# Recurrent layer: products taken from the projection bank, layer-norm scaling on ScalarE, and another order in the prologue

## What was changed

The bonus product (r times u times k) and the low part of v (v minus its rounded high part) read r and v from the PSUM bank, where they read the SBUF copies before. The copies are still made. The bank is therefore released by DVE (`ru`) and no longer by ACT (`r`), and the projections of v and r for chunk 1 go to the other bank. The layer-norm scaling becomes `rstd * x + (-mean * rstd)` on ACT, with two more small GpSimd instructions to form the bias, and the copy of the first column of the shifted tile goes from DVE to ACT, in both layer norms. Two entries of the slot table move. In the prologue the centring of W_v goes ahead of the hidden projection of sequence 0, and the norm, turn and shift of sequence 1 go between the projections of sequence 0.

```diff
         XB, PB, KB, VBK, AB = banks[0:2], banks[2:4], banks[4], banks[5:7], banks[7]
+        VRB = (PB[1], PB[0], PB[1], PB[1])
...
         def sp_x(sp, b):
             if later(b):
-                sp.wait_ge(X_DVE.sem, X_DVE.count(b - 1, "prev"))
+                sp.wait_ge(X_ACT.sem, X_ACT.count(b - 1, "prev"))
...
+        def x_act_norm(act, b):
+            act.wait_ge(X_POOL.sem, X_POOL.count(b, "nmr"))
+            for j in range(TJ):
+                last = act.activation(x_t[:, j, :], x_t[:, j, :], ACT.Identity, bias=nmr[:, j:j + 1], scale=rstd[:, j:j + 1])
+            last.then_inc(X_ACT.sem, 1)
+
         def x_act1(act, b):
             if later(b):
                 act.wait_ge(X_DVE.sem, X_DVE.count(b - 1, "shift"))
             if later(b):
                 act.wait_ge(X_POOL.sem, X_POOL.count(b - 1, f"x5{NG - 1}b"))
+            act.activation(xn[:, :, 0], pr1[:, :], ACT.Copy).then_inc(X_ACT.sem, 1)
...
-        def x_dve_norm(dve, b):
-            dve.wait_ge(X_POOL.sem, X_POOL.count(b, "rstd"))
-            dve.wait_ge(X_DVE.sem, X_DVE.count(b, "mean"))
-            for j in range(TJ):
-                last = dve.tensor_scalar(x_t[:, j, :], x_t[:, j, :], mv[:, j, 0:1], rstd[:, j:j + 1],
-                                         ALU.subtract, ALU.mult)
-            last.then_inc(X_DVE.sem, 1)
-
         def x_dve_shift(dve, b):
             if later(b):
                 dve.wait_ge(X_POOL.sem, X_POOL.count(b - 1, f"x5{NG - 1}b"))
-            dve.tensor_copy(xn[:, :, 0], pr1[:, :]).then_inc(X_DVE.sem, 1)
             dve.wait_ge(X_ACT.sem, X_ACT.count(b, "xn3"))
-            dve.wait_ge(X_DVE.sem, X_DVE.count(b, "prev"))
             dve.tensor_tensor(sx[:, :, :], xn[:, :, 0:T], xn[:, :, 1:T + 1], ALU.subtract).then_inc(X_DVE.sem, 1)
...
             pool.wait_ge(X_DVE.sem, X_DVE.count(b, "mean"))
             alone(pool, passed)
             pool.tensor_scalar(ve[:, :], mv[:, :, 1], 1.0, EPS, ALU.mult, ALU.add).then_inc(X_POOL.sem, 1)
+            pool.tensor_scalar(nmr[:, :], mv[:, :, 0], -1.0, 0.0, ALU.mult, ALU.add).then_inc(X_POOL.sem, 1)
             pool.wait_ge(X_POOL.sem, X_POOL.count(b, "eps"))
             pool.tensor_tensor(rstd[:, :], ve[:, :], mhalf[:, :], ALU.pow).then_inc(X_POOL.sem, 1)
+            pool.wait_ge(X_POOL.sem, X_POOL.count(b, "rstd"))
+            pool.tensor_tensor(nmr[:, :], nmr[:, :], rstd[:, :], ALU.mult).then_inc(X_POOL.sem, 1)
 
...
             else:
-                pe.wait_ge(P_ACT.sem, P_ACT.count(b, f"k{c - 1}"))
+                if c == EC - 1:
+                    pe.wait_ge(P_DVE.sem, P_DVE.count(b, "ru1"))
+                else:
+                    pe.wait_ge(P_ACT.sem, P_ACT.count(b, f"k{c - 1}"))
             pe.matmul(PB[0][:, T:2 * T], d2[:, c * 128:(c + 1) * 128], dh[:, :], start=True, stop=True)
...
             if u:
                 if c == 0:
                     pe.wait_ge(X_POOL.sem, X_POOL.count(b, f"x5{GR}b"))
-                project(pe, PB[1], 1, WR, GR, c).then_inc(P_PE.sem, 1)
+                project(pe, VRB[c], 1, WR, GR, c).then_inc(P_PE.sem, 1)
                 return
-            if c:
-                pe.wait_ge(P_ACT.sem, P_ACT.count(b, f"r{c - 1}"))
+            if c == 0:
+                pe.wait_ge(X_POOL.sem, X_POOL.count(b, f"x5{GV}b"))
+                if later(b):
+                    pe.wait_ge(G_DVE.sem, G_DVE.count(b - 1, "gb"))
+                else:
+                    pe.wait_ge(centred, 1 + EC)
+            elif c == 1:
+                pe.wait_ge(P_ACT.sem, P_ACT.count(b, "k2"))
             else:
-                pe.wait_ge(X_POOL.sem, X_POOL.count(b, f"x5{GV}b"))
-                if later(b):
-                    pe.wait_ge(G_DVE.sem, G_DVE.count(b - 1, "gb"))
-            project(pe, PB[1], 0, WV, GV, c)
+                pe.wait_ge(P_DVE.sem, P_DVE.count(b, f"ru{0 if c == 2 else 2}"))
+            project(pe, VRB[c], 0, WV, GV, c)
...
-            act.activation(v_[:, c, :], PB[1][:, 0:T], ACT.Copy).then_inc(P_ACT.sem, 1)
+            act.activation(v_[:, c, :], VRB[c][:, 0:T], ACT.Copy).then_inc(P_ACT.sem, 1)
             if c or later(b):
                 act.wait_ge(v_in, 128 * (EC * b + c))
-            act.activation(vhi[:, :], PB[1][:, 0:T], ACT.Copy).then_inc(P_ACT.sem, 1)
-            act.activation(r_[:, par, c, :], PB[1][:, T:2 * T], ACT.Copy).then_inc(P_ACT.sem, 1)
+            act.activation(vhi[:, :], VRB[c][:, 0:T], ACT.Copy).then_inc(P_ACT.sem, 1)
+            act.activation(r_[:, par, c, :], VRB[c][:, T:2 * T], ACT.Copy).then_inc(P_ACT.sem, 1)
 
         def p_dve(dve, b, par, c):
 
-            dve.wait_ge(P_ACT.sem, P_ACT.count(b, f"vhi{c}"))
-            dve.tensor_tensor(vlo[:, :], v_[:, c, :], vhi[:, :].bitcast(F32), ALU.subtract)\
-               .then_inc(P_DVE.sem, 1)
             dve.wait_ge(P_ACT.sem, P_ACT.count(b, f"r{c}"))
+            dve.tensor_tensor(vlo[:, :], VRB[c][:, 0:T], vhi[:, :].bitcast(F32), ALU.subtract).then_inc(P_DVE.sem, 1)
             if later(b):
                 dve.wait_ge(SO_PE.sem, SO_PE.count(b - 1, f"o{2 * c}"))
-            dve.scalar_tensor_tensor(zv[:, c, :], r_[:, par, c, :], vcol("bonus", c), k_[:, par, c, :], ALU.mult, ALU.mult)\
+            dve.scalar_tensor_tensor(zv[:, c, :], VRB[c][:, T:2 * T], vcol("bonus", c), k_[:, par, c, :], ALU.mult, ALU.mult)\
...
-            pe.wait_ge(P_ACT.sem, P_ACT.count(b, f"{'kr'[h]}{EC - 1}"))
-            if h == 0:
+            if h:
+                pe.wait_ge(P_DVE.sem, P_DVE.count(b, f"ru{EC - 1}"))
+            else:
+                pe.wait_ge(P_ACT.sem, P_ACT.count(b, f"k{EC - 1}"))
                 pe.wait_ge(X_POOL.sem, X_POOL.count(b, f"x5{GG}b"))
...
+        def k_act_norm(act, b):
+            act.wait_ge(K_POOL.sem, K_POOL.count(b, "nmr"))
+            if later(b):
+                act.wait_ge(K_PE.sem, K_PE.count(b - 1, "fv1"))
+            for j in range(TJ):
+                last = act.activation(xl[:, j, :], x1[:, j, :], ACT.Identity, bias=nmr2[:, j:j + 1], scale=rstd2[:, j:j + 1])
+            last.then_inc(K_ACT.sem, 1)
+
         def k_act1(act, b, h):
             if h == 0:
                 if later(b):
                     act.wait_ge(K_DVE.sem, K_DVE.count(b - 1, "xr"))
+                act.activation(xn2[:, :, 0], pr2[:, :], ACT.Copy).then_inc(K_ACT.sem, 1)
...
-            12: [("P_zk", 1, 0), ("k_norm", -1)], 13: [("X_mix", 1, 3), ("P_zk", 1, 1)], 14: [("P_zk", 1, 2)],
+            12: [("P_zk", 1, 0)], 13: [("X_mix", 1, 3), ("P_zk", 1, 1)], 14: [("P_zk", 1, 2), ("k_norm", -1)],
             15: [("k_turn", -1, 0)], 16: [("X_mix", 1, 4), ("k_turn", -1, 1), ("P_vr", 1, 0, 0), ("k_shift", -1)],
             17: [("P_vr", 1, 0, 1), ("P_low", 1, 0), ("P_shift", 1, 0), ("k_xk", -1), ("k_xr", -1)], 18: [("P_vr", 1, 1, 0)],
             19: [("P_vr", 1, 1, 1), ("P_low", 1, 1), ("P_shift", 1, 1)], 20: [("fk", -1, 0, 0), ("s0c", 1)], 21: [("fk", -1, 0, 1)],
-            22: [("fk", -1, 1, 0), ("X_stat", 2)], 23: [("fk", -1, 1, 1)], 24: [("fr", -1, 0, 0), ("X_norm", 2)],
-            25: [("fr", -1, 0, 1)], 26: [("fr", -1, 1, 0), ("fr", -1, 1, 1)],
+            22: [("fk", -1, 1, 0), ("X_stat", 2)], 23: [("fk", -1, 1, 1)], 24: [("fr", -1, 0, 0)],
+            25: [("fr", -1, 0, 1), ("X_norm", 2)], 26: [("fr", -1, 1, 0), ("fr", -1, 1, 1)],
...
-            for b in range(2):
-                do("x", b)
-                do("loads", b)
-                for name in ("X_stat", "X_norm", "X_turn", "X_shift"):
-                    do(name, b)
-                if b:
-                    do("s0", 0)
-                    do("proj_in", 0)
-                    for step in P_ORDER[:6]:
-                        if step[0] == "z":
-                            do("P_zk", 0, int(step[2]))
-                            continue
-                        do("P_vr", 0, int(step[2]), 0)
-                        do("P_vr", 0, int(step[2]), 1)
-                        do("P_low", 0, int(step[2]))
-                        do("P_shift", 0, int(step[2]))
-                    do("s0c", 0)
-                    do("S_begin", 0)
-                else:
-                    do("X_xx", 0)
-                    do("X_hid", 0)
-                    for m in range(len(MIX)):
-                        do("X_mix", 0, m)
+            def first(step):
+                c = int(step[2])
+                if step[0] == "z":
+                    do("P_zk", 0, c)
+                    return
+                do("P_vr", 0, c, 0)
+                do("P_vr", 0, c, 1)
+                do("P_low", 0, c)
+                do("P_shift", 0, c)
+
+            do("x", 0)
+            do("loads", 0)
+            do("s0", 0)
+            do("x", 1)
+            for name in ("X_stat", "X_norm", "X_turn", "X_shift", "X_xx"):
+                do(name, 0)
+            do("centre", 0)
+            do("X_hid", 0)
+            for m in range(3):
+                do("X_mix", 0, m)
+            do("proj_in", 0)
+            first("zk0")
+            do("X_mix", 0, 3)
```

(60 more changed lines are left out.)

## What the kernel has to compute

```python
def _ln(x, w, b):
    m = jnp.mean(x, axis=-1, keepdims=True)
    v = jnp.mean((x - m) ** 2, axis=-1, keepdims=True)
    return (x - m) * jax.lax.rsqrt(v + EPS) * w + b

# recurrent layer, x is (16, 256, 512), H = 32 heads of S = 16
xn = _ln(x, ln1_w, ln1_b)
sx = _token_shift(xn, state[:, i1])            # the row before, minus this row
xxx = jnp.tanh((xn + sx * maa_x) @ maa_w1).reshape(b, l, 5, 1, EXTRA_MAA)
xxx = jnp.matmul(xxx, maa_w2).reshape(b, l, 5, E)
x5 = xn[:, :, None] + sx[:, :, None] * (maa_stack + xxx)
w = jnp.exp(-jnp.exp(time_decay + jnp.tanh(x5[:, :, 1] @ decay_w1) @ decay_w2))
r = (x5[:, :, 3] @ Wr.T).reshape(b, l, H, S)
k = (x5[:, :, 0] @ Wk.T).reshape(b, l, H, S)
v = (x5[:, :, 2] @ Wv.T).reshape(b, l, H, S)
g = jax.nn.silu(x5[:, :, 4] @ Wg.T)
u = faaaa[None, :, :, None]
def step(s, rkvw):
    r_t, k_t, v_t, w_t = rkvw
    a = k_t[:, :, :, None] * v_t[:, :, None, :]
    out = jnp.einsum('bhk,bhkd->bhd', r_t, u * a + s)
    return (a + w_t[:, :, :, None] * s, out)
_, outs = jax.lax.scan(step, s0, xs)
...                                            # att: outs normalised per head
x = x + att * g @ Wo.T
xn2 = _ln(x, ln2_w, ln2_b)
sx2 = _token_shift(xn2, state[:, i0])
xk = xn2 + sx2 * ffn_maa_k
xr = xn2 + sx2 * ffn_maa_r
x = x + sigmoid(xr @ ffn_Wr.T) * (square(relu(xk @ ffn_Wk.T)) @ ffn_Wv.T)
# then a cross-attention layer and a GELU MLP (512 to 2048 to 512)
```

## Where the time went without the edit

| | |
|---|---|
| median of 3 runs | 3608.64 us (3604.49 to 3609.18) |
| profiled execution | 3609.88 us, span 3608.1 us |
| mean granted TensorE clock | 0.947 |
| PE busy | 3191.2 us (88%) |
| DVE busy | 2501.0 us (69%) |
| ACT busy | 1194.6 us (33%) |
| POOL busy | 1354.2 us (38%) |
| DMA | 127.57 MB, mean 35 GB/s |

### One profiled run, no edit

One profiled execution on the slowest core, in us unless ns is written; L12 is line 12 of the kernel. 1 busy time (PEld: TensorE's weight loads), 2 busy tenths in 40 slices (PEclk: granted clock), 3 DMA queues, 4 the chain that ended last, 5 costly groups with the idle time before them and its releaser, 6 DMA issues. The chain is left out here.

```text
span 3608.1 us, 59897 instructions
## 1 busy us (share of the span) xinstructions
PE 3191.2 (88%) x18432; PEld 2273.7 (63%) x18432; DVE 2501.0 (69%) x4614; ACT 1194.6 (33%) x3342; POOL 1354.2 (38%) x1383
## 2 busy tenths in 40 slices
PE   4899999999999899999976588888888699999999
PEld 3555555555555555555543466666666499999998
DVE  2899999999999999999983555555555443333333
ACT  1122322222222322222221466666666422222221
POOL 1554454545554455545531344344444200000000
PEclk7889999999999999999988799999999799999999
DMA  3001101010001101010001311111110110000000
GB/s 126 22 18 30 31 8 30 25 31 27 10 26 30 30 8 30 25 30 22 10 18 66 116 43 36 47 41 47 36 41 30 62 36 35 35 34 30 30 34 30
DMA packets 95067, 127.57 MB, mean 35 GB/s; under 512 B 21568, under 2 KB 46912, under 8 KB 94880
## 3 DMA queue, kind: packets, MB, share of 16 engines
q1 hardware_dynamic: 94880, 125.21, 10.9%
HBM read 83.22 MB, written 25.17 MB: 30 GB/s over the span
## 5 line engine op out<-in xcount | busy, mean ns | idle before, releaser
L617 POOL TENSOR_TENSOR st<-st,r_ 128x512 f32<-128x512 f32 x512 | 680.1, 1330 | 932.6 <-DVE st L603 932.6
L603 DVE TENSOR_TENSOR_SCAN st<-w_,kv 128x512 f32<-128x512 f32 x512 | 781.1, 1528 | 0.3
L412 PE MATMUL bank<-x,W 128*128 128x256 f32 x2048 | 527.4, 402 | 4.5 <-ACT r_ L473 4.5
L412 PEld LDWEIGHTS bank<-x,W 128*128 128x128 f32 x2048 | 380.8, 196 | 108.8 <-issue 35.7
L1305 POOL TENSOR_SCALAR sc<-sc,rden 128x256 f32<-128x256 f32 x512 | 254.8, 511 | 448.2 <-DVE rden L1278 448.2
L529 PEld LDWEIGHTS bank<-vhl,toall 64*128 64x128 f32 x1024 | 153.0, 193 | 364.9 <-DVE kv L587 188.0
L587 DVE TENSOR_TENSOR kv<-bank,k_ 128x510 f32<-128x510 f32 x512 | 343.5, 674 | 49.6 <-PE bank L529 36.2
L529 PE MATMUL bank<-vhl,toall 64*128 64x256 f32 x1024 | 258.4, 342 | 131.9 <-DVE kv L587 129.6
L1645 DVE CAST glh<-gl 128x256 fp32r<-128x256 f32 x256 | 76.4, 299 | 413.2 <-ACT gl L1635 413.2
L1259 DVE CUSTOM_DVE_ANT_0 sc<-bank,mneg 128x256 f32<-128x256 f32 x512 | 195.7, 419 | 208.3 <-PE bank L1216 193.9
L1288 ACT ACTIVATE sc<-sc,nmx 128x256 f32<-128x256 f32 x512 | 256.2, 503 | 131.8 <-DVE nmx L1269 127.3
(11 more groups left out here) (174 smaller groups left out, 6510.3 us busy)
## 6 DMA issues: line engine op xcount, KB each, us to landing
W<-in_w_b SPq DMA_DIRECT2D x12, 1024.0 KB, 9.2
x_t<-in_x SPq DMA_DIRECT2D x16, 512.0 KB, 3.7
vhl<-vhi SPq DMA_DIRECT2D x256, 32.0 KB, 1.8
vhl<-vlo SPq DMA_DIRECT2D x256, 32.0 KB, 1.8
x<-in_x SPq DMA_DIRECT2D x16, 512.0 KB, 3.9
scratch<-xk SPq DMA_DIRECT2D x16, 512.0 KB, 3.1
h_in<-scratch SPq DMA_DIRECT2D x16, 512.0 KB, 3.6
cx<-in_ctxt SPq DMA_DIRECT2D x16, 512.0 KB, 3.8
```

Source lines behind the costliest of these rows:

```text
L412: last = pe.matmul(bank[:, half * T:(half + 1) * T], W[:, wt, i, c * 128:(c + 1) * 128], x5[:, g, i, :], start=(i == 0), stop=(i == EC - 1))
L603: dve.tensor_tensor_scan(st[:, n % NRING].rearrange("p c t -> p (c t)"), w_[:, par, two, :].rearrange("p c t -> p (c t)"), kv[:, n % NKV]. ...
L617: pool.tensor_tensor(st[:, n % NRING], st[:, n % NRING], r_[:, par, 2 * cp:2 * cp + 2, :], ALU.mult).then_inc(S_POOL.sem, 1)
```

## On the chip

Faster: a run takes 1.3% less time than it did.

The changed kernel takes 3560.52 us (median of 4 runs, 3556.98 to 3567.97) against 3606.76 us (median of 4). The ratio is 0.9872, with a 95% interval of 0.9858 to 0.9886: faster by 46 us, 1.3%.

What follows compares the result with a forecast made beforehand. The prediction took PE to become the bound of the rounds once DVE was relieved. From 3608.6 us it took 70 for the rounds and 15 for the prologue, giving 3524; it predicted 3526 us, range 3493 to 3572.

Steps and rivals of the forecast that it cites:

- the gain forecast for the rounds: Recurrent rounds: each 4.4 us shorter, 70 us over 16 rounds.
- the one for the prologue: Prologue: centring into a DVE gap, second batch's front work between projections; 15 us gained, first projection then starting at 61.63 us.
- the main term: DVE's bonus product in the rounds: r read from the bank, 1.485 to about 0.48 us, 4.0 us a round.
- The low part of v: DVE in the rounds: forming the low part of v may give another 0.5 us a round.
- The copies of the first column: DVE in the rounds: the first column gives about 0.5 us a round.
- The relief of DVE: Rounds: bonus product, low part of v, normalisations and first column together take about 7.4 us a round from DVE.
- a scan that follows sooner meets GpSimd: DVE after a normalisation: the scan meets GpSimd, so only 2.4 of the normalisations' 3.9 us a round come back.
- PE becomes the bound: Rounds: PE loses no work and sets the round, 107.4 us plus round ends and a short wait, about 110.8 us.
- short wait: PE in the rounds: waits briefly for ACT's normalisation behind its exponentials, within the 110.8 us; no separate size.
- The other side of the forecast: Rounds: late ACT tiles and banks released by DVE add 6 us of waits, ending near 3620 us; slower 0.04.

## Review

### Why the prediction was right about the side and wrong about its parts

The prediction was 3526 us in a range of 3493 to 3572, and 3560.5 us was measured. The side is right. The time lies near the slow end of the range, because the gain forecast for the rounds (70 us) was much too large and the one for the prologue (15 us) too small; that the two partly cancel is luck. The sum gives 3524 us; the 2 us to the forecast have no term.

**The main cause.** Of the 46 us, 26 come from the new order of the prologue: with it alone the kernel took 3578.0 us, and the kernel before 3604.1 beside it. Another 19 come from taking r and v from the bank: with the new prologue and these reads, and the norms left on DVE, it took 3559.1 us, and a round went from 115.6 to 114.6 us. The move of the norms and the first column to ACT gave nothing where it was put (3560.5 us with it). From 400 to 1700 us it took 26.5 us from PE's waits for DVE (64.0 to 37.5) and added 24.8 us of waiting for ACT, and the granted clock was 0.96 with it and without. With the scaling of the second norm put ahead of the third projection's exponentials in the same slot, and nothing else changed, the kernel took 3523.7 us: the norm move was then worth 35 us. (The 2 to 3 us that are missing from the 46 lie in the kernel before itself, which took 3606.8 us beside the changed kernel.)

**The durations on DVE** held for the main term. The bonus product was expected at 0.48 us with r read from the bank and took 0.474 (1.485 before). The low part of v, expected to give 0.5 us a round, went from 0.626 to 0.414 us, 0.8 a round. The copies of the first column, expected at 0.5 us a round, had taken 1.1 (0.959 and 0.158 us). The trace agrees with the Trainium skill's page "GPSIMD Engine Reference", Specifications, by which GpSimd shares its SBUF interfaces with VectorE and contends with VectorE instructions that have two SBUF inputs: with one of its two inputs moved to PSUM, the bonus product fell by 1.0 us in the rounds, where GpSimd works beside it, to the 0.48 us that it had taken in the prologue of the kernel before with GpSimd idle.

**The relief of DVE, forecast at 7.4 us a round,** was 10.4 by busy share times round (109.9 to 99.4). I had deducted 1.5 us because a scan that follows sooner meets GpSimd; the mean scan went from 1526 to 1489 ns, so that loss did not show.

**"PE becomes the bound, 107.4 us plus round ends and a short wait, 110.8 us", 4.4 us a round less.** This is the step that failed. A round went from 115.7 to 114.8 us, by 0.9 where I had 4.4; by whole kernels it is 17.5 us over 16 rounds (3578.0 to 3560.5), 1.1 each. PE is idle 6.2 us a round after the change, where the sum had left 3.4 for round ends and the wait for ACT, and busy 108.6 where it had 107.4. Three things are in the gap:
- Part of PE's wait for DVE before could not be won. The loop runs two rounds at a turn. At the head of every second round DVE stands 2.5 to 2.8 us without anything to wait for, which I read as the loop's turn, and PE waits there for DVE, 4.7 to 5.3 us before and still 4.3 to 4.5 us after the change:

```profile
975.89 1.28 DVE L596 TENSOR_TENSOR kv<-bank,k_ 128x510 f32<-128x510 f32 x2 [2.73 <-issue]
```

```profile
976.64 0.79 PE L538 MATMUL bank<-vhl,toall 64*128 64x256 f32 x2 [4.49 <-DVE kv L596]
...
978.21 3.65 PE L414 MATMUL bank<-x,W 128*128 128x256 f32 x8
```

- The "short wait" for ACT was 2.26 us in every round. The forecast named the exponentials in front of it and gave it no price of its own. The scaling's inputs were ready at 1028.2 us in one round, and ACT began it at 1035.2, behind a projection of PE, two exponentials and the copy of k.
- I took PE's busy time as fixed. By the measured length of a round it rose from 107.8 to 108.6 us with the same matmuls, because more of them ran at half rate: a projection of 1.99 us took 3.07 behind the wait for ACT, or up to 3.78 at the head of a round. With the wait for ACT gone (the scaling ahead of the exponentials) the clock over the steady stretch was 0.98 and not 0.96, PE was busy 106.6 us a round, and a round took 112.0 us.

Taking work away from an engine did not help by itself. With half of the gate projection's contraction left out, 3.4 us a round less on PE, the kernel was 45 us slower than the changed one: PE then caught up with DVE, waited 2.04 us and lost 3.2 us more at half rate. With the four instructions that form `xr` cut to two columns, 1.66 us a round less on DVE, it was 17 us slower, with about the same waits and a clock of 0.94 for 0.96. So neither run can say which engine's work bounds the changed round, since in both the lower clock cost more than the work left out. What the round adds up to is PE's work, its waits, and what the lower clock costs. The Trainium skill's page "TensorE: Matmul & The Clock Gate", "What's actually happening", says that the gate follows how busy PE has been, at 1.2 or 2.4 GHz, and these traces agree: after many waits of 2 to 5 us groups of matmuls take 1.5 to 1.9 times as long, at a granted clock of 0.50 to 0.57 of the higher level, and they are back at the full rate some microseconds later.

**The prologue, forecast at 15 us,** gave 26. The first projection work moved from 61.6 to 36.6 us and all that follows moved with it. I had counted the start to be won too cautiously: the rows gave 61.6 against 39.3, and 7 us of these 22 were left out of the forecast. The second sequence's front work, which moved between the projections, cost nothing there: from the first projection to the first product with k it is 35.4 us after and 36.5 before.

**The other side of the forecast** (ACT late and banks released by DVE, 6 us a round, 3620 us) was half true in kind: ACT was late, by 2.26 us a round, with the scaling of the second norm only. The banks released by DVE made no visible wait; no row of PE waits for the bonus product.

What stays open: when a half-rate stretch comes and how long it is. In the changed kernel and in the one with `xr` cut, the same wait of 2.26 us was followed by stretches of different length. With the scaling put first, six of ten waits of 1.8 us were followed by none; in the kernel before with `xr` cut, no wait of 2.1 us was. With the norms on DVE such a stretch came in three rounds where no wait stood directly ahead: a transpose group at 1035.6 us took 1.11 us, about 60 us after a wait of 4.46 us. I can say that the stretches cost time and mostly follow waits, not what brings them on or sets their length.

### What to carry to other kernels

When work moves to an engine that runs in order, its place in that engine's order is worth as much as the move: here one entry turned round made 37 us out of nothing. Price the wait of whoever consumes the moved result, from the time the engine in front of it is free, and not only what the old engine saves. When two engines are both above 90% busy, relief of one is worth at most the waits of the other that the trace names, less those that come from loop turns; what the clock gives or takes comes on top. Read the time of a kernel with work left out beside its granted clock.

### What the runs showed of the hardware that I had not expected

- Removing work made this kernel slower twice: 3.4 us a round of matmuls less gave +45 us at a granted clock of 0.92, and 1.66 us a round of DVE less gave +17 us at 0.94, against 0.96.
- A wait of PE of 2.04 us was followed by groups at half rate (1.93, 2.08 and 3.37 us for 1.07, 1.13 and 1.98), and so was every wait of that length at this place in the kernel with less gate projection; waits of 2.11 us in the kernel before with `xr` cut were followed by none.
- GpSimd's small power of two numbers for the layer norm takes 1671 ns on average in the changed kernel's rounds, where it took 702 ns before; the same instruction took 0.71 us in the prologue. With the new prologue and the reads from the bank but the norms left on DVE it is 702 ns too, so the difference comes with the move of the norms; why is open.
